# Gate steps moved to the head of their rounds, two weight jobs moved to later rounds, and part of the first exchange issued from Pool's queue, in a DiT block

### What is the reference?

```python
# x (8, 1024, 576), c (8, 576); 16 heads of 36; MLP 2304; all float32
ada = silu(c) @ ada_w + ada_b                       # six vectors of 576 for each sequence
shift_msa, scale_msa, gate_msa, shift_mlp, scale_mlp, gate_mlp = split(ada, 6, axis=1)
def attention(x):                                   # over the HEADS of one token, "nthd,ntkd->nthk"
    q, k, v = (x @ qkv_w + qkv_b).reshape(n, t, 3, H, DH) parts
    p = softmax(einsum('nthd,ntkd->nthk', q * DH**-0.5, k))
    return einsum('nthk,ntkd->nthd', p, v).transpose(0, 2, 1, 3).reshape(n, t, d) @ proj_w + proj_b
x = x + gate_msa * attention(layernorm(x) * (1 + scale_msa) + shift_msa)
x = x + gate_mlp * mlp(layernorm(x) * (1 + scale_mlp) + shift_mlp)   # fc1, exact gelu, fc2
```

### What was edited?

The three gate steps go first in their rounds (10, 11, 12) in place of second, and all drains but the last of each such round are done in that round in place of the next. Jobs 11 and 12 (the last two parts of the projection weight) go from rounds 10 and 11 to rounds 12 and 13, and the jobs 13 and 14 (first parts of fc1) from 13 and 14 to 14 and 15. Round 5 loses its one unit, and 18 units in place of 17 go ahead of round 0; the turning of three banks stops after 15 units. One load of adaLN weights is issued at round 4 in place of 5. Of the first quarter's 40 exchange DMAs, 16 are issued by Pool, on Pool's queue and with semaphores of their own, the other 24 by SyncE as before.

```diff
--- before.py
+++ after.py
@@ -63,15 +63,16 @@
 LATE_ROUND = "b S f k T h u O g A E x l v j".split()
 LATE_FROM = 20
 
-TILES_BESIDE = [2, 2, 2, 2, 2, 1, 0, 2, 2, 2, 2, 2, 2, 2, 0, 2, 2, 2, 2, 2, 2, 2, 0, 0, 0, 0, 0, 0, 0, 0, 0, 0]
+ROTATED = 15
+TILES_BESIDE = [2, 2, 2, 2, 2, 0, 0, 2, 2, 2, 2, 2, 2, 2, 0, 2, 2, 2, 2, 2, 2, 2, 0, 0, 0, 0, 0, 0, 0, 0, 0, 0]
 HALVES_BESIDE = [0, 0, 0, 0, 0, 0, 0, 0, 0, 0, 0, 0, 0, 0, 0, 0, 0, 0, 0, 0, 0, 0, 1, 1, 1, 1, 1, 1, 1, 1, 0, 1]
-ADA_LOADS = {1: (0, 5), 2: (1, 6), 3: (2, 7), 4: (3, 8), 5: (4,)}
+ADA_LOADS = {1: (0, 5), 2: (1, 6), 3: (2, 7), 4: (3, 8, 4)}
 ADA_AFTER = {1: "W3", 3: "J0", 4: "J5 J1", 5: "J6 J2", 6: "J7", 7: "J3 J8", 8: "J4", 9: "J9"}
 GATES_BESIDE = {10: 0, 11: 1, 12: 2}
-JOB_AFTER = [8, 10, 11, 13, 14, 16, 18, 29, 30]
+JOB_AFTER = [8, 12, 13, 14, 15, 16, 18, 29, 30]
 NORM_AFTER = 30
 
-BESIDE = ["B2", "Y1", "B3 W1", "", "B4", "L", "B5 L", "L", "B6 L", "L", "Y2", "", "W2", "", "Y3", "", ""]
+BESIDE = ["B2", "Y1", "B3 W1", "", "B4", "L", "B5 L", "L", "B6 L", "L", "Y2", "", "W2", "", "Y3", "", "", ""]
 
 
 TAIL = ("Q32 T31 P0 O30 R0 Q33 P1 O31 F0 Q34 P2 R1 X0 X1 F1 I0 X2 I1 N0 R2 X3 I2 N1 X4 I3 F2 I4 N2 P3 N3 R3 P4 N4 F3 R4 "
@@ -104,7 +105,8 @@
     for i in range(last):
         fills = [("U",) + tiles.pop(0) for _ in range(TILES_BESIDE[i])] + [("P",) + halves.pop(0) for _ in range(HALVES_BESIDE[i])]
         if i in GATES_BESIDE:
-            fills.insert(1, ("G", GATES_BESIDE[i], 0))
+            fills.insert(0, ("G", GATES_BESIDE[i], 0))
+        here = max(1, len(fills) - 1)
         copies = [({"U": "H", "P": "R", "G": "D"}[step], a, b) for step, a, b in fills]
         added = [("F", a, b) for step, a, b in behind if step == "R"], [("F", a, b) for step, a, b in copies[:1] if step == "R"]
         chunk = [turned.pop(0)] if turned else []
@@ -116,7 +118,7 @@
             "E": [("E", i, 0)],
             "O": [("O", i - 2, 0)] if i >= 2 else [],
             "b": behind, "f": added[0],
-            "u": fills[:1], "h": copies[:1], "g": added[1], "v": fills[1:],
+            "u": fills[:1], "h": copies[:here], "g": added[1], "v": fills[1:],
             "k": low,
             "l": [turns.pop(0)] if turns else [],
             "x": [("X",) + c for c in chunk],
@@ -125,7 +127,7 @@
         }
         for part in ROUND if i < LATE_FROM else LATE_ROUND:
             order += parts[part]
-        behind = copies[1:]
+        behind = copies[here:]
         low = [("I",) + c for c in chunk] + [("K", j, 0) for j in jobs]
         job += len(jobs)
         if GQ < i < last and (i - 1) % GQ == 0:
@@ -272,6 +274,7 @@
         att_mm, att_high, att_low = sem("att_mm"), sem("att_high"), sem("att_low")
         u_mm, u_high, u_low = sem("u_mm"), sem("u_high"), sem("u_low")
         qkv_stored = [sem(f"qkv_stored{s}") for s in range(OUT)]
+        qkv_pooled = [sem(f"qkv_pooled{s}") for s in range(OUT)]
         mask_in = [sem("mask_in0"), sem("mask_in1")]
         ones_set, v_mm, v_copied, s_mm, max_done, shift_done, exp_done = (
             sem(n) for n in ("ones_set", "v_mm", "v_copied", "s_mm", "max_done", "shift_done", "exp_done"))
@@ -389,9 +392,15 @@
 
         SENT = [6 if f == 2 * FULL else 3 if f < 2 * FULL else 2 for f in range(FT)]
 
+        POOLED = [3 if f == 2 * FULL else 1 for f in range(FT)]
+
         def stores_done(n):
 
-            return sum(16 * SENT[u % FT] for u in range(n % OUT, n + 1, OUT))
+            return sum(16 * (SENT[u % FT] - (POOLED[u] if u < FT else 0)) for u in range(n % OUT, n + 1, OUT))
+
+        def pooled_done(n):
+
+            return sum(16 * POOLED[u] for u in range(n % OUT, min(n + 1, FT), OUT))
 
         def stored_order(dst, src, top, f):
 
@@ -420,10 +429,9 @@
             return BANK_O if c == 0 and k % 2 else BANK_T
 
 
-        BEFORE = len(BESIDE)
         fill_banks, fill_before, last_use = {}, {}, {}
         for n, at in enumerate(at for at in order if at[0] in "UPG"):
-            bank = n % 3 if n < BEFORE else min((0, 1), key=lambda k: last_use[k][0])
+            bank = n % 3 if n < ROTATED else min((0, 1), key=lambda k: last_use[k][0])
             fill_banks[at], fill_before[at] = bank, last_use.get(bank, (None, None))[1]
             last_use[bank] = (n, at)
 
@@ -431,6 +439,39 @@
             return fill_banks[at]
 
         COLUMN_BANKS = (0, 1, BANK_V)
+        def send(engine, signals, a, f, chosen):
+
+            u, s = a * FT + f, a % 2
+            high, low = qkv_out[:, u % OUT, 0, :], qkv_out[:, u % OUT, 1, :]
+
+            def rows(part, first, end, dst):
+
+                engine.dma_start(dst, part[first:end]).then_inc(signals[u % OUT], 16)
+
+            if f < 2 * FULL:
+                k, half, at = f // FULL, f % FULL // 2 * PAIR, f % 2 * ROWS
+                for r, part in enumerate(((low, high, high), (high, high, low))[k]):
+                    if chosen(f, r):
+                        rows(part, 0, P, qk_in[r * DH + at:r * DH + at + ROWS, s, k, half:half + PAIR])
+            elif f == 2 * FULL:
+                for k, parts in enumerate(((low, high, high), (high, high, low))):
+                    for r, part in enumerate(parts):
+                        if chosen(f, 3 * k + r):
+                            rows(part, k * REM, (k + 1) * REM, qk_in[r * DH + 2 * ROWS:(r + 1) * DH, s, k, :])
+            elif f < FT - 1:
+                half, at = (f - V_TILE) // 2 * PAIR, (f - V_TILE) % 2 * ROWS
+                for r, part in enumerate((low, high)):
+                    if chosen(f, r):
+                        rows(part, 0, P, v_in[r * DH + at:r * DH + at + ROWS, s, half:half + PAIR])
+            else:
+                for r, part in enumerate((low, high)):
+                    if chosen(f, r):
+                        rows(part, 0, REM, v_in[r * DH + 2 * ROWS:(r + 1) * DH, s, :])
+
+        def by_pool(f, r):
+
+            return r == (2 if f < 2 * FULL else 1) if f != 2 * FULL else r >= 3
+
         G_MAIN = 512
         G_COLUMNS = 2 * (D - G_MAIN)
         block = ctx.enter_context(nc.Block())
@@ -470,31 +511,6 @@
             x_rows = x[0].rearrange("(p i) d -> p i d", i=NT)
             LAG = 4
 
-            def send(a, f):
...
             for n, (step, a, b) in enumerate(order):
                 if step == "H":
 
@@ -506,7 +522,7 @@
 
                         sp.wait_ge(wq_low, PAIRS)
                     sp.wait_ge(u_low, a * FT + b + 1)
-                    send(a, b)
+                    send(sp, qkv_stored, a, b, lambda f, r: a > 0 or not by_pool(f, r))
 
                 if step == "L" and (a, b) == (NQ - 1, KC - 1):
 
@@ -603,6 +619,12 @@
             for step, a, b in order[:order.index(("G", 0, 0))]:
                 if step == "Y":
                     deviations(a)
+                if step == "H" and a == 0:
+
+                    if b == V_TILE:
+                        pool.wait_ge(wq_low, PAIRS)
+                    pool.wait_ge(u_low, b + 1)
+                    send(pool, qkv_pooled, a, b, by_pool)
                 if step == "B" and a == FULL:
 
                     pool.wait_ge(wq_low, FULL)
@@ -712,6 +734,8 @@
                     act.wait_ge(u_mm, n + 1)
                     if n >= OUT:
                         act.wait_ge(qkv_stored[n % OUT], stores_done(n - OUT))
+                        if n - OUT < FT:
+                            act.wait_ge(qkv_pooled[n % OUT], pooled_done(n - OUT))
                     dst = qkv_out[:, n % OUT, 0, :]
                     for to, of, _ in stored_order(dst, ps[:, fill_bank("U", a, b), 0:QT], dst, b):
                         last = act.activation(to, of, ACT.Copy, scale=QSCALE / WSCALE)
@@ -1152,9 +1176,11 @@
                             pe.wait_ge(mask_in[1], 32)
                         for u in range((c + 1) * FT - OUT, (c + 1) * FT):
                             pe.wait_ge(qkv_stored[u % OUT], stores_done(u))
+                            if c == 0:
+                                pe.wait_ge(qkv_pooled[u % OUT], pooled_done(u))
                     if a == 0:
 
-                        pe.wait_ge(u_low, BEFORE - BEFORE % 3)
+                        pe.wait_ge(u_low, ROTATED)
                         pe.wait_ge(ln1_low, len(early_turns))
 
                     if a >= 2:
```

### Where does the old version spend its time?

One profiled execution on the slowest core, in us unless ns is written; L12 is line 12 of the kernel. 1 busy time (PEld: TensorE's weight loads), 2 busy tenths in 40 slices (PEclk: granted clock), 3 DMA queues, 4 the chain that ended last, 5 costly groups with the idle time before them and its releaser, 6 DMA issues.

```text
span 493.5 us, 11322 instructions; the slowest of 8 cores (481.9 to 493.5 us)
## 1 busy us (share of the span) xinstructions
PE 424.8 (86%) x3848; PEld 358.7 (73%) x3848; DVE 270.7 (55%) x604; ACT 187.4 (38%) x458; POOL 87.1 (18%) x81
## 2 busy tenths in 40 slices
PE   0588879898178698899888999999999999999995
PEld 0567768786157587788667778888888888888884
DVE  2689727876242676588965745673334442342224
ACT  2157247965232566477733233213111221111110
POOL 5312122422003988800000000000000000000000
PEclk9999979979777889899899999999999999999998
DMA  7995369846513269730110313010000100010001
GB/s 222 329 254 108 81 168 242 183 112 144 116 43 114 70 196 231 186 112 2 57 42 2 97 49 117 7 49 1 1 1 1 49 3 1 1 49 0 2 1 49
DMA packets 32385, 43.09 MB, mean 87 GB/s; under 512 B 3639, under 2 KB 22085, under 8 KB 32202
## 3 DMA queue, kind: packets, MB, share of 16 engines
q1 hardware_dynamic: 26987, 24.53, 19.9%
q0 software_dynamic: 2304, 8.82, 7.0%
q10 hardware_dynamic: 3039, 9.02, 6.2%
HBM read 30.28 MB, written 2.36 MB: 66 GB/s over the span
## 4 chain that ended last, share of the span: by engine, by line
PE 65%; DVE 8%; issue 8%; SPq 6%; ACT 6%; DMA 4%; POOL 1%; DVEq 0%; ACTq 0%; POOLq 0%
PE ps L1247 21%; PE ps L1272 20%; PE ps L1129 11%; SPq L480 5%; PE ps L1217 4%; DMA w_l<-L_cond_ada_w 3%; PE ps L1063 2%; PE ps L1180 2%; PE ps L1164 1%; ACT probs_h L745 1%; DMA stage_gates<-L_cond_proj_w 1%; DVE qkv_out L890 1%; ACT probs L737 1%; DVE stats L781 1%; PE ps L1171 1%
## 5 line engine op out<-in xcount | busy, mean ns | idle before, releaser
L1272 PE MATMUL ps<-big 128*128 128x288 f16 x864 | 116.3, 286 | 0.0
L1129 PE MATMUL ps<-xh,big 128*128 128x256 f16 (+1 forms) x504 | 80.6, 298 | 21.5 <-DVE stage_gates L905 12.5
L1272 PEld LDWEIGHTS ps<-big 128*128 128x128 f16 x864 | 84.4, 98 | 19.6
L770 ACT ACTIVATE big<-ps,f_bias 128x256 f32<-128x256 f32 x72 | 34.0, 474 | 165.4 <-PE ps L1247 162.2
L1129 PEld LDWEIGHTS ps<-xh,big 128*128 128x128 f16 (+1 forms) x504 | 51.9, 107 | 35.1 <-issue 26.4
L999 DVE CAST big<-big 128x256 f16<-128x256 f32 x72 | 21.0, 292 | 101.9 <-ACT big L770 101.9
L1247 PE MATMUL ps<-xh,w_h 128*128 128x256 f16 x360 | 62.8, 273 | 0.0
L1247 PE MATMUL ps<-xh,w_l 128*128 128x256 f16 x360 | 58.9, 273 | 0.0
L1247 PE MATMUL ps<-xl,w_h 128*128 128x256 f16 x288 | 43.2, 273 | 0.0
L1247 PEld LDWEIGHTS ps<-xh,w_h 128*128 128x128 f16 x360 | 35.2, 98 | 5.8
L1247 PEld LDWEIGHTS ps<-xh,w_l 128*128 128x128 f16 x360 | 35.2, 98 | 4.1
(11 more groups left out here) (135 smaller groups left out, 662.1 us busy)
## 6 DMA issues: line engine op xcount, KB each, us to landing
big<-qkv_out SPq DMA_DIRECT2D x128, 64.0 KB
stage_gates<-L_cond_fc_w SPq DMA_DIRECT2D x9, 576.0 KB, 4.2
big<-L_cond_qkv_w ACTq DMA_DIRECT2D x7, 640.0 KB, 18.8
tok<-L_cond_fc_w POOLq DMA_DIRECT2D x6, 576.0 KB, 5.8
w_l<-L_cond_ada_w ACTq DMA_DIRECT2D x4, 576.0 KB, 10.9
w_l<-L_cond_ada_w POOLq DMA_DIRECT2D x4, 576.0 KB, 8.8
out<-tok SPq DMA_DIRECT2D x3, 576.0 KB, 2.8
tok<-x_blocks ACTq DMA_DIRECT2D x1, 1152.0 KB, 26.8
```

The source lines that it names most:

```text
L770: act.activation(gelu[:, m % 3, :], ps[:, fc1_bank(m), 0:QT], ACT.Gelu, bias=f_bias[:, m:m + 1], scale=1 / WSCALE).then_inc(gelu_done, 1)
L1129: last = pe.matmul(ps[0:m, bank, 0:QT], wa[:, 0:m], xa[:, quarter(a)], start=(i == 0), stop=(i == PASSES - 1))
L1272: last = pe.matmul(ps[:, 2 * u + k, 0:HALF], ga[:, m % 3, u * P:(u + 1) * P], wa[:, m, k * HALF:(k + 1) * HALF], start=(m == 0 and i == 0) ...
```

### How long did it take before?

| | us |
|---|---|
| time before, median of 3 runs | 495.66 (495.28 to 496.55) |
| the profiled execution, its own time | 495.24 |
| its span on the slowest core (core 4), and over all cores | 493.5; 481.9 to 493.5 |
| TensorE busy / VectorE / ScalarE / Pool on core 4 | 424.8 / 270.7 / 187.4 / 87.1 |
| TensorE waits for the drains of the gates (L905, L908) on core 4 | 12.5 and 2.1 |
| TensorE waits for the first exchange at round 0 on core 4 | 5.3 |

### What happened to the run time?

The edit saved 3.9% of the run time.

The changed kernel takes 476.69 us (median of 4 runs, 475.1 to 477.78) against 495.96 us of the kernel before beside it: ratio 0.9609, 95% interval 0.9578 to 0.9641, so 19.3 us less.

The account below looks back on a forecast made before the run. The prediction took attention, where the change acts, to be bound by order, not by TensorE's work. Savings of 11.5 and 3 us less charges of 2.5 and 1 gave 11 us: 495.7 to 484.7 us, range 479.5 to 490.5.

Parts of the forecast that it names:

- where the stall comes from: Round 10: ScalarE stands 9.9 us before job 11's late weight, so TensorE waits 10.2 us for the first gate's drain.
- the gate part: Gate drains: moving jobs later and draining gates in their own round saves 11.5 of 14.6 us of TensorE waits.
- two charges: After the gates: jobs 11 and 12 beside Pool's splitting cost 2.5 us, less slack on SyncE's queue 1 us.
- the exchange part: Before round 0: 16 fewer transfers on SyncE's queue and one more unit shrink the 5.3 us wait, saving 3 us.
- The rival: Pool's late transfers hold round 0 by 8 us, two jobs beside Pool hold VectorE: 498 us; slower given 0.06.

### Why was the prediction right in its direction and too small in its size?

In what follows a round is one of the 32 steps of attention, a unit is 14 matmuls that make 128 features of qkv for a quarter of the tokens, a gate step makes a part of the gate vectors with TensorE, its drain copies that part out of PSUM, and a job loads and splits a piece of a weight.

**The main cause of the measured outcome** is the stretch of three rounds around the gates, rounds 11 to 13. As a mean over the cores they took 39.8 us before and take 20.7 now, 19.1 of the 19.5 us by which the mean span fell. Two parts of the change do it in nearly equal shares, and within these rounds they add up: with only the weight jobs moved to later rounds these rounds took 30.6 us and the kernel 484.19 (beside 495.51 unchanged); with only the gates put first and drained in their own round 29.7 us and 485.12; with both 20.7 us and 478.61. Over the whole kernel the mean span fell by 10.4, 9.2 and 16.8 us, so some of the two gains is given back outside these rounds when both are there.

**Right: where the stall comes from.** The prediction read that ScalarE stands 9.9 us before the weight of job 11, that everything behind it stands too, and that TensorE's wait of 10.2 us for the first gate's drain is this wait under another name. With the jobs moved alone that wait fell to 2.4 us and round 11 from 18.2 to 9.2. With the gates moved alone ScalarE still waited 6.6 us on core 4 for that weight, and TensorE 6.9 us, now for the drain of a unit. In the changed kernel no drain of a gate holds TensorE on core 4 in rounds 10 to 13.

**Wrong, the step that failed: the value of the gate part was counted in waiting time alone.** The prediction took 14.6 us of waits and called 11.5 of them saved. Two errors lie in that term.

- Size: idle time of TensorE in the three rounds went from 14.7 to 1.2 us, so 13.5 were saved and not 11.5. A drain in its own round left little new waiting there (on core 4, 1.5 us for units' drains in three pieces, from round 10 on). What the prediction didn't have is that the first gate, moved to the head of round 10, now waits 1.8 us for the last piece of its adaLN sum; that is part of the 1.4 us given back before round 11.
- A term left out, the larger one (5.6 us against 2.0): the same matmuls took 25.1 us before and 19.5 after, 5.6 us less, because they ran at a higher granted clock (0.70, 0.79 and 0.78 before; 1.00, 0.84 and 1.00 after). In the trace of before this stood in plain sight: on core 4 the second unit behind the wait for the third gate's drain took 1.92 us for its first eight matmuls, and the unit ahead of it 1.03 us for the same number. A wait of 2 us with half the clock behind it costs more than the 2 us.

Whether these 5.6 us go with the waits was tried. With the jobs moved and the three short waits that remained (2.35, 2.35 and 2.09 us) filled with matmuls that nobody reads, the three rounds became 3.4 us shorter, with the clock at 1.00, 0.94 and 0.95 in place of 0.93, 0.79 and 0.79, and the real matmuls took 19.6 us in place of 23.3, as short as the 19.5 of the changed kernel. With only the long stall of round 11 filled in the kernel before, round 11 gained 1.5 us and the two rounds behind it almost nothing (0.6 together). So a TensorE kept busy through the waits gets the clock back close behind them, and the long stall isn't the one whose clock costs most. The waits aren't the whole of it: in round 12 of the changed kernel TensorE never waits, and the clock is still 0.84 as a mean, behind the many small matmuls of the last gate. How the 5.6 us divide between waits and small matmuls stays open.

The rows show two levels: a single unit matmul of the rounds before took 0.27 or 0.42 us on core 4, with only a few between, and keeping the engine active raised the granted clock of round 11 to 1.00. The Trainium skill, "TensorE: Matmul & The Clock Gate", section "What's actually happening", says that the array's clock is throttled to 1.2 GHz by default and that activity releases it to 2.4 GHz. This case's rows agree with that.

**Wrong: two charges that came due only in part.** The prediction charged 2.5 us for the projection weight's low halves, which now run beside Pool's splitting, and 1 us for less slack on SyncE's queue. It put the cost on VectorE at about 4 us, taking both low halves as full ones; the second is a small one (64x576, 0.74 us before). On core 4 the two took 2.75 and 1.46 us, in place of 1.35 and 0.74, so VectorE paid 2.1 us; but the four fc1 low halves became shorter (median 1.68 in place of 3.39 us), TensorE's idle time in rounds 14 and 15 fell from 3.2 to 2.7 us as a mean over the cores, and rounds 14 to 30 are longer by 1.2 us in all, against the 3.5 charged.

**Nearly right: the exchange part, 3 us.** Round 0 starts 3.0 us earlier (65.0 to 62.0), and the mean span is 3.8 us shorter than with gates and jobs alone (2.7 over several executions of each). The reason was half right. The transfers on Pool's queue are the cause: with them back on SyncE's queue and 18 units kept, round 0 started at 65.9 us and the kernel took 479.45. The extra unit ahead of round 0 gains nothing by itself; it fills the wait (5.8 to 2.6 us on core 4), and the rounds 0 to 7 that are rid of it hardly get shorter (41.2 to 40.9 us there), though TensorE is busy for 3.0 us less. That fits rounds bound by the order of their steps and not by TensorE's work; it was not tried by itself.

**The rival** was that Pool's transfers land late enough to hold round 0 by 8 us. They took 5.0 us from issue to landing in the median (64 KB each), and no wait for the exchange is left at round 0. What had held round 0 was SyncE's one queue. The prediction read it as 44 transfers in 32.72 us without a break, 0.74 us each; that row is a merged one. On the chain of before one issue takes 0.55 to 0.60 us in most pieces, and from 43 us on they follow each other closely, up to the last one of the first quarter, on core 4:

```profile
60.68 0.57 SPq L480
61.25 0.05 issue
61.30 3.35 DMA big<-qkv_out
64.65 0.35 issue
65.00 0.62 PE ps L1164 x4
```

In the changed kernel SyncE issues its last transfer of the first quarter at 56.80 us. The Trainium skill, "DMA: Bandwidth & Descriptors", section "SWDGE vs HWDGE vs iDMA", says that the hardware path, which SyncE uses, has the faster setup. The rows don't contradict it: the one transfer of SyncE's queue above landed in 3.35 us, Pool's in 5.0.

**Error of the whole.** 11.5 + 3 - 2.5 - 1 = 11.0 was forecast. Measured by the same terms: 13.5 of waits, 5.6 of clock, 3.0 at round 0, less 1.4 given back before round 11 and 1.2 after round 13, together 19.5. The missing clock term alone takes 484.7 to 479.1, below the range, which started at 479.5.

### What carries over to other kernels?

Price a wait of TensorE by what the rows behind it show too: compare the time of the same group of matmuls right behind the wait with its time elsewhere, and add the difference to the idle time that you hope to save. When a list of steps is walked in order by every engine, a load that one engine waits for stops its neighbours under other names; follow the chain to the DMA before you name the cause, and then look at the short waits beside it as well, as here three of some 2 us were worth as much as the one of 10. Work moved into a wait is free, but don't count on it to shorten the place that it left: here eight rounds with one unit less took 40.9 us in place of 41.2.

### What did the runs show of the hardware that I had not expected?

- Behind a wait of 2.1 us units ran at half the clock in part, though not at once: the unit right behind it starts at full speed. In the kernel before, TensorE on core 4 (timeline: start us, us, engine, line, operation):

```profile
158.31 1.03 PE L1129 MATMUL ps<-xh,big 128*128 128x256 f16 x8 [2.10 <-DVE stage_gates L908]
...
160.68 1.92 PE L1129 MATMUL ps<-xh,big 128*64 128x256 f16 x8
```

  But waiting is not the only thing ahead of such a fall. In the changed kernel TensorE never stood still in round 12 (9.37 us long, 9.37 busy on core 4), and its clock was 0.82 there; the fall lies behind the float32 matmuls of 64 columns and the 1-column ones of the last gate. The same instructions don't always bring it: seven of the eight cores had 0.82 in this round, and core 5 had 1.00 and took 7.7 us for it. On core 4:

```profile
128.83 0.36 PE L1076 MATMUL ps<-ones,w_h 128*128 128x1 f32 x2
...
131.06 1.83 PE L1153 MATMUL ps<-xh,big 128*128 128x256 f16 x8
...
136.95 1.04 PE L1153 MATMUL ps<-xh,big 128*128 128x256 f16 x8
```

- Issuing one exchange transfer holds SyncE for 0.55 to 0.60 us in most pieces of the chain above (0.57 at 60.68 us) and Pool for 0.54 us or a little more. In the changed kernel, Pool on core 4:

```profile
43.35 0.54 POOL L449 DMA_DIRECT2D big<-qkv_out  x1 [0.67 <-DVE qkv_out L914]
...
55.85 1.19 POOL L449 DMA_DIRECT2D big<-qkv_out  x2 [0.63 <-POOL rstd L585]
```

  So 40 transfers of the first quarter are over 20 us of issuing in one queue (an estimate, 40 times 0.55), and two queues side by side took the exchange off the path although Pool had its own work between.
